# A layer of graph attention and two of directed graph convolution: the second low half ahead of a root, and the first passes in another order

## The chip, the cores and the metric

The kernel runs on one core of one Trainium2 chip. The metric is the device time of one execution in microseconds; the median of several runs is compared. The core's engines are TensorE (PE, matrix products), VectorE (DVE), ScalarE (ACT), GpSimd (POOL) and SyncE (SP, which here only issues DMAs).

## What is computed

The input x is 128 graphs of 64 nodes with 384 features, and adj 128 matrices of 64 x 64. Two residual blocks follow each other, cut here to what matters:

```python
# block 0: attention with 12 heads of 32 features
h = relu(layernorm(x))
q, k, v = h @ Wq + bq, h @ Wk + bk, h @ Wv + bv          # split into heads
s = q @ k.T / sqrt(32) + beta * adj;  s = where(adj > 0, s, -9e15)
x1 = x + softmax(s) @ v
# block 1: two layers (the first is called E in the kernel, the second F)
z = relu(layernorm(x1))
for r in (0, 1):
    a = softmax(z0 @ z0.T / sqrt(384)) * adj             # z0: this layer's input
    attn = a / (a.sum(-1) + 1e-10)
    c = (attn * upper) @ (z0 @ Wl.T + bl) + diag(attn) * (z0 @ Ws.T + bs) + (attn * lower) @ (z0 @ Wr.T + br)
    z0 = relu(layernorm(c) * g + b)
out = x1 + z0
```

## The kernel before, in words

The work is cut into 32 units of 4 graphs (256 nodes, two tiles of 128). To keep the accuracy of 32 bits, an operand of a product is split into two 16-bit halves, hi and lo (`hi = cast(x)`, `lo = x - hi`), and a product is three products: hi with lo, lo with hi, hi with hi.

A software pipeline runs over the units. Pass i does for unit i the attention block (`u0 = i`), for unit i-1 the first convolution layer (`uE`), for unit i-2 the second (`uF`), for unit i-3 the output (`uO`), and the normalisation of x for unit i+2. The passes -2 to 3 and 30 to 34 are written out one by one; passes 4 to 29 are one loop of the program. `is_first(u)` holds for unit 0 in the passes written out. Each engine has its own list of instructions, in the order in which its `body(i)` names them, and an engine does them strictly in that order; between engines semaphores keep the order. So an instruction that waits holds up all that is behind it on its engine, and a DMA on SP that waits for its data holds up the DMAs behind it.

What one pass does, as far as the change touches it:

- PE: keys and queries of unit i (54 products, L419, banks 0 to 2), values (18, L429), the transposition of c_E for the second layer (L411), the first products of the first layer with hT_E (36, L457, `weigh_sides`), the scores (72, L510), the similarities (L444), further products of the layers, `flip_attention` (L476), `attend` (96, L532), the rest of the layers, and `context` (L491).
- ACT: `relu_split` (z in 16 and in 32 bits from x1, L636 and L639), `query_key_hi` for three banks (L704), `norm_apply` of c_E (L614), values, `weigh_hi` (a cast of d_full, L649), `exp_scores` (two exponentials per tile, L694 and L696), the similarity's exponential, the scaling `attn` (L675).
- POOL: the addition of the value bias to the residual (L896), `weigh_lo` (L849), `subtract_max` (L872), `probabilities_lo` (p_nat, L880), `weigh_adjacency` (m_s and ea, L834 and L840), the addition that gives x1 (L936), the roots (`inverse_root`: four instructions of two columns, L814 to L825) and the low halves of z (`first_layer_lo`, z_nat, L866) and of the next attention input (`attention_input_lo`, h_nat, L858).
- DVE: low halves of q, k and v (L1068, L1074), the output y (L1090, L1094), `weigh_full` (a bank plus bias, L1034), `score_sums` and the maxima (L1053, L1059), `attention_sums` (easum, den, rden, L992 to L998), the division of attention's output (L1151, L1153), and the statistics for the four normalisations (L974, L978).
- SP: loads the residual (x_res), turns z_nat into hT_E and h_nat into hT_A and p_nat into pT (transposing DMAs), spreads q over the block-diagonal buffer qx_both (four DMAs), doubles v, loads adj, and stores x1.

The weights are loaded as nine matrices of 32 bits into buffers that are used for something else later (`w_landing`), and are split by ACT (w_hi, scaled by 16, L607) and DVE (w_lo, L963): matrices 0 to 2 (q, k, v) in pass -2, 3 to 5 (first layer) and 6 to 8 (second layer) in pass 0. SP issues the loads of 6 to 8 and those of six bias rows in pass 0 ahead of the transpositions of pT. POOL scales the bias rows by 16 (L922) in pass 0 behind `weigh_adjacency`'s place. The product with the weights 6 to 8 is first needed in pass 2.

Of the kernel before, what the change touches and what calls it, by code (L numbers as in the profile page):

```python
# [111 lines left out]
def build(nc, x, adj, weights, cols, rows, biases, beta, out):  # L112
    U = x.shape[0] // UG
    ctx = ExitStack()
    with ctx:
# [44 lines left out]
        x1_old = sb("x1_old", [P, T, D])  # L160
# [34 lines left out]
        def chunks_of(*bufs):  # L195
# [95 lines left out]
        def _(sp):  # L291
# [13 lines left out]
            for n in range(3):  # L305
# [6 lines left out]
                if n == 2:  # L312
                    sp.dma_start(x_res[:, :, :], x_rows(0)).then_inc(sem["xres_in"], 16)
                    load_adj0(0)
            def body(i):
                uE, uO, v = i - 1, i - 3, i - 1
                if live(i) and live(i - 1):
                    sp.wait_ge(sem["x1_saved"], due("x1_saved", i - 1))
                    sp.wait_ge(sem["z_hi"], due("z_hi", i - 1))
                    sp.wait_ge(sem["z_full"], due("z_full", i - 1))  # L320
                    sp.dma_start(x_res[:, :, :], x_rows(i)).then_inc(sem["xres_in"], 16)
                if live(uE):
                    if live(uE - 1):
                        sp.wait_ge(filled["DE"], nth("DE", uE - 1, 5))
                    sp.wait_ge(sem["z_hi"], due("z_hi", uE))
                    sp.wait_ge(sem["z_lo"], due("z_lo", uE))
                    sp.nop(nofuse=True)
                    sp.dma_start_transpose(hT["E"][:, :, :, :].rearrange("p c x (t n) -> p (c x t) n", t=T),
                                           z_nat[:, :, :, :, :].rearrange("p c x t d -> p (c x t d)"))\
                      .then_inc(sem["hE_turned"], 16)  # L330
                if live(i):
                    sp.wait_ge(sem["q_lo"], due("q_lo", i, 3))
                    sp.wait_ge(sem["q_hi"], due("q_hi", i, 3))
                    if is_first(i):
                        sp.wait_ge(zeroed, 1)
                    if live(i - 1):
                        sp.wait_ge(filled["S"], nth("S", i - 1, 3))
                    for j in range(HC):
# [27 lines left out]
                if is_first(i):  # L366
# [5 lines left out]
                    for n in range(6, 9):  # L372
                        load_weight(n)
# [825 lines left out]
```

## Time and profile before

| what | value |
|---|---|
| median of 3 runs | 1268.79 us (1267.3 to 1269.85) |
| the profiled execution's own time | 1265.7 us |
| its span, first to last instruction | 1264.1 us |
| PE busy | 1163.3 us (92%) |
| POOL busy | 1011.1 us (80%) |
| DVE busy | 949.5 us (75%) |
| ACT busy | 736.4 us (58%) |
| mean granted clock of TensorE | 0.973 |
| chain that ended last, share of PE | 87% |

The busy time of an engine is the sum over its instructions; register, branch and waiting instructions don't count. The chain that ended last is followed back from the last instruction: at each step to what released it, or to the instruction before it on its engine. "Issue" in it is time in which an engine waited for nothing that the profile shows. The clock is TensorE's granted clock as a part of full speed.

### The profile page before, as it was taken

How to read it: one execution, taken by the hardware profiler on the slowest of the kernel's cores; microseconds unless marked ns; L12 is line 12 of the kernel's file. 1: busy time of each engine (PE TensorE's matmuls, PEld its weight loads, DVE VectorE, ACT ScalarE, POOL GpSimd, SP SyncE). 2: the span in 40 equal slices, each digit the busy share in tenths (PEclk: the TensorE clock that was granted, in tenths of full speed). 3: DMA queues.
4: the chain of work that ended last, by engine and by line, in shares of the span. 5: the costliest groups of instructions: out<-in, count | busy, mean ns of one | idle time of the engine just before them, and what ended most of it. 6: DMA issues, size and time to landing. Idle time of an engine off the chain costs nothing.

```text
span 1264.1 us, 45450 instructions
## 1 busy us (share of the span) xinstructions
PE 1163.3 (92%) x16832; PEld 829.2 (66%) x16832; DVE 949.5 (75%) x2052; ACT 736.4 (58%) x1662; POOL 1011.1 (80%) x1271
## 2 busy tenths in 40 slices
PE   3259999999999999999999999999999999999774
PEld 2247776767777777677777776777777767777442
DVE  3645877778888787788887878888878778877643
ACT  3445565666565666566656565666565656664531
POOL 3556888898888888988888889888888898887743
PEclk9689999999999999999999999999999999999887
DMA  7665655566655555666564556665655566655211
GB/s 201 161 134 117 127 108 120 121 145 133 144 121 126 111 123 120 145 133 143 121 129 111 121 120 145 133 142 121 131 110 120 121 143 134 142 111 113 61 16 25
DMA packets 385404, 154.93 MB, mean 123 GB/s; under 512 B 340304, under 2 KB 377040, under 8 KB 385360
## 3 DMA queue, kind: packets, MB, share of 16 engines
q1 hardware_dynamic: 376656, 141.74, 50.4%
q0 software_dynamic: 8704, 12.58, 6.0%
q8 instruction: 29, 0.48, 0.2%
q14 instruction: 15, 0.12, 0.0%
HBM read 40.25 MB, written 25.17 MB: 52 GB/s over the span
## 4 chain that ended last, share of the span: by engine, by line
PE 87%; DVE 3%; POOL 3%; issue 2%; DMA 2%; ACT 1%; SPq 0%; POOLq 0%; DVEq 0%; ACTq 0%
PE bank L457 31%; PE bank L429 22%; PE bank L419 13%; PE bank L510 5%; PE bank L491 5%; PE bank L532 4%; PE bank L444 3%; PE bank L476 1%; PE bank L411 1%; DMA qx_both<-q_both 1%; DMA hT_E<-z_nat 1%; DVE c_F L1043 1%; DMA hT_A<-h_nat 0%; DVE c_E L1043 0%; POOL p_nat L880 0%
## 5 line engine op out<-in xcount | busy, mean ns | idle before, releaser
L1034 DVE TENSOR_TENSOR d_full<-bank,bias_rows 128x384 f32<-128x384 f32 x256 | 142.2, 555 | 117.6 <-PE bank L457 117.2
L457 PE MATMUL bank<-w_hi,hT_E 128*64 128x384 f16 x1536 | 208.7, 332 | 16.5 <-issue 11.4
L457 PE MATMUL bank<-w_hi,hT_F 128*64 128x384 f16 x1536 | 200.8, 330 | 0.0
L419 PE MATMUL bank<-hT_A,w_hi 128*128 128x256 f16 x1152 | 193.4, 275 | 0.0
L419 PE MATMUL bank<-hT_A,w_lo 128*128 128x256 f16 x576 | 158.9, 276 | 20.0 <-DMA hT_A<-h_nat 18.1
L849 POOL TENSOR_TENSOR d_half_E<-d_full,d_half_E 128x384 f16<-128x384 f32 x128 | 127.7, 1104 | 14.8 <-ACT d_half_E L649 14.5
L457 PEld LDWEIGHTS bank<-w_hi,hT_E 128*64 128x64 f16 x1536 | 98.9, 111 | 58.9 <-issue 33.9
L457 PE MATMUL bank<-w_lo,hT_E 128*64 128x384 f16 x768 | 133.7, 331 | 0.0
L457 PE MATMUL bank<-w_lo,hT_F 128*64 128x384 f16 x768 | 127.7, 328 | 0.3 <-issue 0.3
L849 POOL TENSOR_TENSOR d_half_F<-d_full,d_half_F 128x384 f16<-128x384 f32 x128 | 114.8, 916 | 12.2 <-ACT d_half_F L649 12.2
L457 PEld LDWEIGHTS bank<-w_hi,hT_F 128*64 128x64 f16 x1536 | 87.7, 110 | 54.8 <-issue 20.0
L419 PEld LDWEIGHTS bank<-hT_A,w_hi 128*128 128x128 f16 x1152 | 113.8, 99 | 13.8
L694 ACT ACTIVATE p_nat<-s 128x768 f16<-128x768 f32 x64 | 53.5, 837 | 115.4 <-POOL s L872 115.4
L880 POOL TENSOR_TENSOR p_nat<-s,p_nat 128x768 f16<-128x768 f32 x64 | 104.7, 1654 | 13.8 <-ACT s L696 13.4
L872 POOL TENSOR_TENSOR s<-s,s_max 128x768 f32<-128x768 f32 x64 | 104.7, 1827 | 4.9 <-DVE s_max L1059 4.9
L429 PE MATMUL bank<-w_hi,hT_E 128*128 128x384 f16 x384 | 104.9, 328 | 0.6 <-issue 0.6
L429 PE MATMUL bank<-w_hi,hT_F 128*128 128x384 f16 x384 | 104.7, 328 | 0.0
L649 ACT CAST d_half_E<-d_full 128x384 f16<-128x384 f32 x128 | 63.7, 529 | 67.2 <-DVE d_full L1034 67.2
L429 PE MATMUL bank<-w_hi,hT_A 128*128 128x384 f16 x384 | 98.8, 326 | 0.0
L866 POOL TENSOR_TENSOR z_nat<-z,z_nat 128x384 f16<-128x384 f32 x64 | 58.6, 915 | 50.3 <-ACT z L639 50.3
L896 POOL TENSOR_TENSOR x_res<-x_res,param_rows 128x768 f32<-128x768 f32 x32 | 58.2, 1818 | 49.3 <-DVE y L1094 48.2
L675 ACT ACTIVATE attn<-ea,rden 128x128 f32<-128x128 f32 x128 | 41.0, 390 | 92.0 <-POOL ea L840 72.3
(133 smaller groups left out, 3231.2 us busy)
## 6 DMA issues: line engine op xcount, KB each, us to landing
v_dup<-v_both SPq DMA_DIRECT2D x128, 198.0 KB, 5.5
x_ln<-x SPq DMA_DIRECT2D x32, 384.0 KB, 3.9
x_res<-x SPq DMA_DIRECT2D x32, 384.0 KB, 3.1
qx_both<-q_both SPq DMA_DIRECT2D x128, 96.0 KB, 2.3
out<-x_res SPq DMA_DIRECT2D x32, 384.0 KB, 2.5
out<-y POOLq DMA_DIRECT2D x32, 384.0 KB, 7.0
adj<-adj SPq DMA_DIRECT2D x64, 64.0 KB, 2.4
adjs<-adj SPq DMA_DIRECT2D x31, 128.0 KB, 4.1
```

The costliest lines, as they stand in the source:

```text
L419: last = nc.tensor.matmul(out_ap, wh[:, w, c, m * P:(m + 1) * P], h_[:, c, hh, node0:node0 + nodes], start=(n == 0), stop=(n == 3 * C - 1))
L429: last = nc.tensor.matmul(out_ap, h_[:, c, hh, t * P:(t + 1) * P], wh[:, w, c, :], start=(n == 0), stop=(n == 3 * C - 1))
L457: last = nc.tensor.matmul(out[side * N:(side + 1) * N, 0:D], h_[:, c, hh, at], wh[:, wround(r, which), c, :], start=(n == 0), stop=(n == 3 ...
L491: last = nc.tensor.matmul(ps(g, t)[own, 0:D], aT[:, ah, slot + t, own], d_half[stage_][:, t, gr, dh, :], start=(n == 0), stop=(n == 2))
L510: last = nc.tensor.matmul(dst, qx[qh][:, c * UG + graph, slot:slot + 2, :].rearrange("p h q -> p (h q)"), k_half[kh][:, c, graph * N:(grap ...
L649: nc.scalar.copy(d_half[stage_][:, t, gr, 0, :], d_full[:, of, gr, :])\
L849: nc.gpsimd.tensor_tensor(d_half[stage_][:, t, gr, 1, :], d_full[:, of, gr, :], d_half[stage_][:, t, gr, 0, :], ALU.subtract)\
L866: nc.gpsimd.tensor_tensor(z_nat[:, :, 1, t, :], z1[:, t, :].rearrange("p (c d) -> p c d", c=C), z_nat[:, :, 0, t, :], ALU.subtract).then_i ...
L872: nc.gpsimd.tensor_tensor(rows_of, rows_of, s_max[:, t, :].unsqueeze(2).to_broadcast([P, PAIRS * G, N]), ALU.subtract).then_inc(sem["s_sub ...
L880: nc.gpsimd.tensor_tensor(p_nat[:, t, :, 1:3, :], s[:, t, :, :].rearrange("p a (g k) -> p a g k", g=G), p_nat[:, t, :, 0:4:3, :], ALU.subt ...
L896: nc.gpsimd.tensor_tensor(x_res[:, :, :], x_res[:, :, :], param_rows[:, 0:1, :].to_broadcast([P, T, D]), ALU.add)\
L1034: nc.vector.tensor_tensor(dst, ps(g, 3 * t + which)[:, 0:D], bias_rows[:, r, which // 2, :], ALU.add)\
```

## The change

In every pass, POOL does both `first_layer_lo` instructions (the low halves of z, which SP's transposition of z_nat waits for) ahead of `inverse_root("E")`; before, the second stood behind that root. The other edits are in the passes written out:

- Pass 0: SP issues the two transpositions of pT ahead of the bias loads and of the weight loads 6 to 8. The splitting of these weights leaves pass 0 on ACT and DVE and stands in pass 1: on ACT behind `similarity_exp`, on DVE ahead of `attention_sums`. ACT's wait for all low halves of the weights moves from pass 1 to pass 2. POOL scales the bias rows at the start of pass 1.
- Pass 1: SP moves the queries (qx_both) first, then turns z_nat, then loads the residual; before it was the residual, z_nat, queries. ACT does all three `query_key_hi` ahead of `relu_split`. PE does the scores ahead of the first products with hT_E. `weigh_hi`, `weigh_lo` and `weigh_full` of the first layer's first tile stand behind the exponentials, the probabilities and the score sums.
- The unused buffer x1_old becomes w_space of 5 x 384 columns, and some weights land in it instead of in buffers that are now written earlier.

```diff
@@ late, last
-        late = chunks_of(*(b[:, :, :].rearrange("p t d -> p (t d)") for b in (c_s["E"], c_s["F"], x1_old, y, z1)))
+        late = chunks_of(*(b[:, :, :].rearrange("p t d -> p (t d)") for b in (c_s["E"], c_s["F"], y, z1, w_space)))
@@ last
-                         d_half["E"][:, :, :, :, :].rearrange("p t g x d -> p (t g x d)").bitcast(F32))
+                         w_space[:, 2:5, :].rearrange("p t d -> p (t d)"))
@@ SP
+                if is_first(uE):
+                    move_queries(i)
+                    turn_first_layer(uE)
+                    load_residual(i)
+                else:
+                    if live(i) and live(i - 1):
+                        load_residual(i)
+                    if live(uE):
+                        turn_first_layer(uE)
+                    if live(i):
+                        move_queries(i)
...
-                if is_first(i):
-                    for r in range(2):
...
-                    for n in range(6, 9):
-                        load_weight(n)
                 if joint_live(v):
...
                           .then_inc(sem["p_turned"], 16)
+                if is_first(i):
+                    for r in range(2):
...
+                    for n in range(6, 9):
+                        load_weight(n)
@@ PE
+                if is_first(uE):
+                    scores(i, u0)
+                    pe.wait_ge(w_lo_done, 6 * C)
                 if live(uE):
-                    if is_first(uE):
-                        pe.wait_ge(w_lo_done, 6 * C)
                     pe.wait_ge(sem["hE_turned"], due("hE_turned", uE))
                     pe.nop(nofuse=True)
                     weigh_sides(i, "DE", "E", 0, 0, range(G))
-                if live(u0):
+                if live(u0) and not is_first(uE):
                     scores(i, u0)
@@ ACT
+                if is_first(uE):
+                    query_key_hi(u0, 0)
+                    query_key_hi(u0, 1)
+                    query_key_hi(u0, 2)
                 if live(uE):
                     relu_split(uE)
...
                 if live(uF):
+                    if is_first(uF):
+                        act.wait_ge(w_lo_done, 9 * C)
...
+                if is_first(uE):
+                    weigh_hi("E", uE, 0)
                 if joint_live(v):
                     similarity_exp(v)
+                if is_first(uE):
+                    split_weights(range(6, 9))
@@ POOL
+                if is_first(uE):
+                    pool.wait_ge(bias_in, 96)
+                    nc.gpsimd.tensor_scalar(bias_rows[:, :, :, :], bias_rows[:, :, :, :], WS, None, ALU.mult)\
+                        .then_inc(bias_scaled, 1)
...
+                if is_first(uE):
+                    weigh_lo("E", uE, 0)
...
                     inverse_root("1", u0)
                     first_layer_lo(u0, 0)
+                    first_layer_lo(u0, 1)
                 if live(uE):
                     inverse_root("E", uE)
-                if live(u0):
-                    first_layer_lo(u0, 1)
@@ DVE
-                if is_first(uE):
-                    dve.wait_ge(bias_scaled, 1)
-                if live(uE):
+                if live(uE) and not is_first(uE):
                     weigh_full("DE", "E", 0, uE, 0, range(2))
...
                     score_sums(u0, 1)
+                if is_first(uE):
+                    dve.wait_ge(bias_scaled, 1)
+                    weigh_full("DE", "E", 0, uE, 0, range(2))
...
-                if is_first(u0):
-                    split_weights(range(6, 9))
                 if live(uF):
                     weigh_full("DF", "F", 1, uF, 0, range(3))
                     weigh_full("DF", "F", 1, uF, 1, (0,))
+                if is_first(uE):
+                    split_weights(range(6, 9))
                 if joint_live(v):
                     attention_sums(v)
```

## Rows read from the trace of the kernel before

**Rows 1.** Busy time by stretch: bounds, length, busy us (instructions) per engine, clock, DMA.

```profile
30.00:70.00 40.00, 14.51 (x240) 11.89 (x240) 23.47 (x41) 19.58 (x39) 21.33 (x21) 0.74 0.55 140
583.07:619.09 36.02, 35.88 (x526) 25.65 (x527) 28.96 (x64) 22.53 (x51) 31.14 (x39) 1.00 0.58 127
```

**Rows 2.** Waits of PE, 18 to 200 us: total us, times, longest.

```profile
PE bank L532 <- DMA pT<-p_nat: 22.2, 2, 21.3
```

**Rows 3.** Waits of PE, 200 to 1100 us.

```profile
PE bank L457 <- issue: 5.0, 22, 0.3
```

**Rows 4.** Waits of PE, 1100 to 1264 us.

```profile
PE bank L457 <- DMA hT_E<-z_nat: 2.6, 2, 2.1
...
PE bank L510 <- DMA qx_both<-q_both: 1.1, 1, 1.1
```

**Rows 5.** Timeline of SP, passes 0 and 1: start, duration, what.

```profile
39.24 1.32 SPq L369 DMA_DIRECT2D bias_rows<-biases  x2
...
47.49 5.05 SPq L389 DMA_TRANSPOSE pT<-p_nat  x2
```

**Rows 6.** Chain that ended last, 25 to 190 us: start, duration, what.

```profile
47.16 4.11 POOL bias_rows L922
...
55.81 4.31 DVE w_lo L963 x9
...
93.46 2.75 PE bank L532 x96
```

**Rows 7.** Timeline of POOL, passes 0 and 1.

```profile
38.73 3.81 POOL L880 TENSOR_TENSOR p_nat<-s,p_nat 128x768 f16<-128x768 f32 x2
...
69.74 1.78 POOL L858 TENSOR_TENSOR h_nat<-x_ln,h_nat 128x384 f16<-128x384 f32 x2
...
72.64 1.80 POOL L896 TENSOR_TENSOR x_res<-x_res,param_rows 128x768 f32<-128x768 f32 x1 [1.11 <-DMA x_res<-x]
...
82.62 1.47 POOL L872 TENSOR_TENSOR s<-s,s_max 128x768 f32<-128x768 f32 x1 [0.73 <-DVE s_max L1059]
...
85.97 3.42 POOL L880 TENSOR_TENSOR p_nat<-s,p_nat 128x768 f16<-128x768 f32 x2
```

**Rows 8.** Timeline of PE in pass 0 and of DVE in pass 1.

```profile
54.52 2.75 PE L532 MATMUL bank<-v_dup,pT 128*64 128x33 f16 x96 [21.34 <-DMA pT<-p_nat]
...
89.84 0.29 DVE L992 TENSOR_REDUCE easum<-m_s 128x2 f32<-128x128 f32 x1 [3.44 <-POOL m_s L834]
```

**Rows 9.** Instructions that write w_lo, 30 to 62 us: ns min/median/max, starts.

```profile
L963 DVE SCALAR_TENSOR_TENSOR w_lo<-d_half_F,w_hi x4: 553/554/558, 55.8 to 57.2; 128x384 f16<-128x384 f32 x4
...
L963 DVE SCALAR_TENSOR_TENSOR w_lo<-c_F,w_hi x2: 1984/1988/1991, 39.1 to 41.0; 128x384 f16<-128x384 f32 x2
```

**Rows 10.** Chain that ended last, 570 to 584 us.

```profile
573.22 6.00 PE bank L419 x54
...
582.15 0.66 PE bank L411 x6
582.81 0.27 issue
```

**Rows 11.** Timeline, 573 to 612 us: POOL, then ACT, then SP.

```profile
577.83 0.91 POOL L866 TENSOR_TENSOR z_nat<-z,z_nat 128x384 f16<-128x384 f32 x1
...
575.84 0.69 ACT L639 ACTIVATE z<-x_res,shift,rstd 128x384 f32<-128x384 f32 x1
...
578.02 1.30 ACT L614 ACTIVATE c_E<-c_E,shift_E,rstd_E 128x384 f32<-128x384 f32 x2
...
578.89 1.47 SPq L328 DMA_TRANSPOSE hT_E<-z_nat  x1
```

**Rows 12.** Transpositions into hT_E, 200 to 1100 us, issue to landing.

```profile
DMA to landing us min/median/max: 3.7/3.8/3.8
```

**Rows 13.** Chain that ended last, 1186 to 1200 us.

```profile
1194.63 3.77 DMA hT_E<-z_nat
1198.40 0.24 issue
```

More of the change, by code:

```diff
@@ L314, in _, with load_residual, turn_first_layer @@
                     load_adj0(0)
+            def load_residual(i):
+                sp.wait_ge(sem["x1_saved"], due("x1_saved", i - 1))
+                sp.wait_ge(sem["z_hi"], due("z_hi", i - 1))
+                sp.wait_ge(sem["z_full"], due("z_full", i - 1))
+                sp.dma_start(x_res[:, :, :], x_rows(i)).then_inc(sem["xres_in"], 16)
+            def turn_first_layer(uE):
+                if live(uE - 1):
+                    sp.wait_ge(filled["DE"], nth("DE", uE - 1, 5))
+                sp.wait_ge(sem["z_hi"], due("z_hi", uE))
+                sp.wait_ge(sem["z_lo"], due("z_lo", uE))
+                sp.nop(nofuse=True)
+                sp.dma_start_transpose(hT["E"][:, :, :, :].rearrange("p c x (t n) -> p (c x t) n", t=T),
+                                       z_nat[:, :, :, :, :].rearrange("p c x t d -> p (c x t d)"))\
+                  .then_inc(sem["hE_turned"], 16)
@@ new lines, in move_queries @@
+            def move_queries(i):
+                sp.wait_ge(sem["q_lo"], due("q_lo", i, 3))
+                sp.wait_ge(sem["q_hi"], due("q_hi", i, 3))
+                if is_first(i):
+                    sp.wait_ge(zeroed, 1)
+                if live(i - 1):
+                    sp.wait_ge(filled["S"], nth("S", i - 1, 3))
+                for j in range(HC):
+                    rows_j = slice(j * HD, (j + 1) * HD)
+                    sp.dma_start(qx_both[rows_j, :, j, :],
+                                 q_both[rows_j, :, :, :].rearrange("p x c (g q) -> p (x c g) q", q=N))\
+                      .then_inc(sem["qx_moved"], 16)
@@ L331, in body @@
-                if live(i):
-                    sp.wait_ge(sem["q_lo"], due("q_lo", i, 3))
-                    sp.wait_ge(sem["q_hi"], due("q_hi", i, 3))
-                    if is_first(i):
[L335 to L338, printed above, removed]
-                        rows_j = slice(j * HD, (j + 1) * HD)
-                        sp.dma_start(qx_both[rows_j, :, j, :],
-                                     q_both[rows_j, :, :, :].rearrange("p x c (g q) -> p (x c g) q", q=N))\
-                          .then_inc(sem["qx_moved"], 16)
+                if is_first(uE):
[9 more added lines that the diff above has]
+                        move_queries(i)
@@ L713, in body @@
                 u0, uE, uF, uO, v = i, i - 1, i - 2, i - 3, i - 1
+                if is_first(uE):
+                    query_key_hi(u0, 0)
+                    query_key_hi(u0, 1)
+                    query_key_hi(u0, 2)
                 if live(uE):
                     relu_split(uE)
-                if live(u0):
+                if live(u0) and not is_first(uE):
                     query_key_hi(u0, 0)
@@ L720, in body @@
                     norm_apply("E", uF, c_s["E"], c_s["E"], "zE")
+                if live(u0) and not is_first(uE):
+                    query_key_hi(u0, 2)
                 if live(u0):
-                    query_key_hi(u0, 2)
                     value_hi(u0, 0)
@@ L909, in body @@
                                                 hT["F"][:, c, 0, :], ALU.subtract).then_inc(sem["tF_lo"], 1)
-                if live(uE):
+                if live(uE) and not is_first(uE):
                     weigh_lo("E", uE, 0)
@@ L1107, in body @@
                     value_lo(u0, 1)
-                if is_first(uE):
-                    dve.wait_ge(bias_scaled, 1)
-                if live(uE):
+                if live(uE) and not is_first(uE):
                     weigh_full("DE", "E", 0, uE, 0, range(2))
```

35 lines of the change are left out of this document (6 added, 29 removed).

## The prediction

> **What bounds the kernel now.** I read the table by stretches first. In a pass in the middle (583 to 619 us) the tensor engine is busy 35.88 of 36.02 us, and POOL 31.14; in the stretch from 30 to 70 us it is busy 14.51 of 40 [rows 1]. So the middle is bound by matmuls, and what can be won there is only the tensor engine's idle time. The waits say where that lies. Before 200 us the longest wait is for the turned probabilities, 22.2 us in two, one of them 21.3 [rows 2]. Between 200 and 1100 us only one kind of wait is left: 22 of 0.3 us or less, 5.0 in all, each just ahead of the first product of hT_E [rows 3]. After 1100 us there are 2.6 us for the transfer hT_E and 1.1 for qx_both that this change touches [rows 4]. The changes aim at these places: a late transposition of pT in pass 0, a long chain in pass 1, and the transposition of z_nat in each pass.
>
> **Pass 0: probabilities turned ahead of the loads.** POOL has p_lo done at 38.73 + 3.81 = 42.54 us [rows 7]. SP issues the transposition at 47.49 only, as it stands behind six bias loads and nine weight loads, which it issues from 39.24 on [rows 5]. The change puts it ahead: issue of the second tile at 42.6. Before, from 47.49 to the first of the 96 products of attend, at 54.52, took 7.03 us, with the loads still in the DMA queues [rows 8]; in pass 1, from p_lo's end at 85.97 + 3.42 = 89.39 to attend at 93.46, it took 4.1 [rows 6, 7]. These are the bounds. The loads for v_dup are then still under way, so I take 4.6: attend(0) starts at 47.2, not 54.52.
>
> What was next on the path? Three things stood between attend and the end of pass 0: the product's banks waited for DVE, which sat in w_lo, 4.31 us for nine [rows 6]. That split leaves pass 0. The loads that move behind the transpositions are issued from about 45 to 54 us; they are needed at 75, so they cost nothing there. SP is free again at about 55.5, q of unit 1 is done at about 55.8: a near tie, and cover of over 3 us lies behind it (below).
>
> Chain from 47.2: attend 2.75 [rows 6]; the 54 products of q and k 6.00 [rows 10] and half a microsecond for the slow beginning: all keys at 56.4. The three pairs of ACT now all stand ahead of relu_split: +0.9, then relu_split, four activations of 0.69 that overlap a little [rows 11]: 2.5, so 59.8; the second z_lo 0.9: 60.7; attention_input_lo 1.78 [rows 7]: 62.5.
>
> **Pass 1: what is late next.** On POOL the scaling of the bias rows moves here: 4.11 us [rows 6], to 66.6. Its landing (six loads from 45 us on) hides behind the chain. Then the residual's addition, 1.80 [rows 7]: 68.4. Meanwhile qx_both is issued from 55.8 on and lands at about 62; scores ahead of hT_E's products give the maxima at about 65 and 67: 3.4 us of cover for SP. So POOL, not the scores, starts the next chain: from the first subtract_max to the end of p_lo took 6.8 us (82.62 to 89.39) [rows 7]; without its two waits 6.4, so p_lo at 74.8 and pT landed at 79. That is 14 us before 93.46. But it isn't what attend(1) will wait for. Ahead of it on PE stands flip_attention, and that hangs on DVE's easum, which now stands behind the nine w_lo of weights 6 to 8. ACT makes their w_hi behind the exponentials: exponentials, two casts of d_half and the similarity's exponential end some 6.6 us after 68.4, at 75.0. Nine w_lo take 4.31 us [rows 6], one in 0.475 as they follow each other, after a first w_hi of 0.5: 79.8 if nothing disturbs them.
>
> Something does. A w_lo takes 553 ns while POOL is idle, and 1984 to 1991 ns while POOL subtracts between tiles in the SBUF at 39 to 43 us [rows 7, 9]. Here POOL has four such instructions beside them (two d_lo, m_s, ea), to about 78.6. One w_lo passes per POOL instruction, five at 0.475 follow: 81.2. In pass 1 easum started at 89.84 [rows 8] and flip_attention was done 2.75 us later, where attend could have started; so attend(1) starts at 83.95 instead of 93.46 [rows 6]: **9.5 us**. Bounds: undisturbed, and pT 0.7 sooner, 11.7; with four w_lo at 1.99 and five at 0.475 from 75.4 on (85.8), 5.0. I take 9.5, nearest to the row in which POOL works beside them. The Trainium skill ("SBUF — State Buffer", section "Who interferes with whom") says that a DVE instruction with two SBUF inputs contends with a GpSimd instruction that reads SBUF, and that the shared pair is locked for the whole instruction; 553 against 1991 ns agrees. Without that rule the term would be 10.9.
>
> After attend(1) everything of pass 1 and 2 stands as before relative to it, so the shift is kept.
>
> **Every pass: the second z_lo ahead of root E.** In the pass at 575 us ACT's second z ends at 575.84 + 0.69 = 576.53. POOL does root E first, z_lo at 577.83 + 0.91 = 578.74, and SP issues hT_E at 578.89 [rows 11]; with the median of 3.8 us to the landing [rows 12] that gives 582.7. Where the product plainly waits for that transfer, at 1198, it starts 0.24 after the landing [rows 13]: 582.93 here; it started at 583.07, 0.27 after the last transposition on PE [rows 10]. So I read the idle time that the trace calls issue as the end of this transfer, a photo finish. In 25 passes from 222 to 1088 us the gaps sum to 5.4 us (0.14 to 0.28 each; the view counts the 22 largest, 5.0) [rows 3]. The change starts z_lo at 576.6: the issue comes 1.2 us sooner, more than the gap. An unhindered handover overlaps by up to 0.07, so the term is 5.4 to 7.1; I take **6.4**. From below: nothing, if the gap is the price of the handover itself.
>
> What it costs: root E starts at 577.5, not 576.5; ACT's c_E then ends at about 580.2, instead of 578.02 + 1.30 [rows 11]. PE first reads it at 582.15 [rows 10], so 1.9 us of cover. Root F behind both moves by 0.1. SP's qx issue waits for q_lo at about 579.2 and for hT_E's issue, and becomes earlier.
>
> The same order pays more where a wait ends with it: in pass 3 a gap of 1.0 us ahead of hT_E's products, in pass 2 0.9 ahead of the scores (SP issues qx behind hT_E), pass 4 0.3: **2.2**. At the end: 0.6 of the 2.6 us for hT_E at 1124, the 1.1 us for qx_both and 0.1 beside it at 1161 [rows 4]; and at 1194.63 the issue, which waited for z_lo behind root E [rows 13], comes 1.8 us sooner, while the root that c_E needs is 0.35 later, leaving 1.6. Together **3.4**.
>
> **Sum.** 9.5 + 6.4 + 2.2 + 3.4 = 21.5 us. The profiled execution took 1265.7 us (span 1264.1), so 1244.2 for such a one; the median of the three runs, 1268.79, stands 3.1 above it, and I carry that over: 1268.8 - 21.5 = **1247** us.
>
> **Rivals.**
> A, the start pays less: the w_lo wait longer for POOL, or the transpositions among v_dup's traffic take 7 us as before, or the bias scaling lands later on POOL. For it: 1991 ns per w_lo [rows 9]. Against: only four POOL instructions stand beside them. The start gives 2 to 5 instead of 9.5, the rest 12: 1268.8 - 12 - 3.5 = 1253.
> B, the gap of 0.2 us per pass isn't the transfer. For it: the trace names no releaser [rows 3]. Against: 3.8 + 0.24 after the issue meets the start within 0.14 us [rows 10 to 13]. It takes 6.4 off: 1253.5.
> C, slower: root E becomes late in each pass. Should z_lo's own wait and the delay of c_E pass the 1.9 us of cover, every pass pays the excess at the transposition of c_E on PE; from an excess of 0.7 us in 30 passes it outweighs the 21.5. At 1.0 us: 1268.8 - 21.5 + 30 = 1277. Against: ACT's z is done at 576.53 [rows 11], just when the root began, so z_lo waits for nothing and c_E keeps its cover.
> D, the reordering of the first passes does nothing, as its work only trades places (bias scaling and weight split come back in pass 1 in full): 1268.8 - 12 = 1257. For it: both stand on the path there. Against: from 42.54 to 54.52 us the tensor engine only waited for the transposition [rows 2, 8].
>
> **Chances.** The forecast (1243 to 1251) 0.66, A 0.14, B 0.10, D 0.06, C 0.04. A measurement of this kernel can tell 0.2% (2.5 us) from no change; all but C lie beyond it: faster 0.94, within 0.02, slower 0.04. The range reaches over A, B and D: 1240 to 1258.
>
> **What would show it.** Attend(0) at about 47 us, attend(1) at about 84, with flip_attention ahead of it waiting for ACT's attn, and DVE's w_lo of over 1 us beside POOL until 81. POOL's bias scaling at 62 to 67. In the middle a period of 35.8 instead of 36.1 us, no idle time ahead of hT_E's products, hT_E issued about 5 us before them instead of 4.2. Wrong would be: an attend(1) after 89, a middle period still of 36.1, or idle time ahead of c_E's transposition.

## The result, and the profile after

The changed kernel takes 1258.54 us (median of 4 runs, 1256.92 to 1258.79), the kernel before on the same chip 1268.05 (4 runs, 1266.75 to 1269.85): a ratio of 0.9921, 95% interval 0.9904 to 0.9939. That is 9.5 us less, where 21.5 were forecast; the time lies 0.5 us above the upper end of the range. The profiled execution took 1256.92 us (span 1255.3, against 1264.1 before). I compare it with the profiled execution before (1265.7): 8.8 us of difference.

The table by stretches, for the same two stretches as [rows 1] (bounds, length, then busy us and instructions of PE, its weight loads, DVE, ACT and POOL, granted clock, share of DMA, GB/s):

```profile
30.00:70.00 40.00, 22.28 (x397) 18.49 (x399) 28.08 (x50) 16.87 (x33) 25.75 (x24) 0.83 0.87 195
583.00:619.00 36.00, 35.70 (x524) 24.93 (x522) 28.98 (x63) 22.36 (x51) 31.10 (x40) 1.00 0.58 121
```

The start has 7.8 us more of tensor work in the same 40 us, at a granted clock of 0.83 instead of 0.74. In the middle there is less of it: 35.70 busy in 36.00 us, against 35.88 in 36.02. The waits of the tensor engine, first 18 to 200 us, then 200 to 1100, then 1100 to 1256 (us in total, times, longest), answer to [rows 2 to 4]:

```profile
PE bank L546 <- DMA pT<-p_nat: 13.2, 1, 13.2
PE bank L490 <- ACT attn L690: 12.5, 1, 12.5
...
PE bank L458 <- POOL hT_F L934: 2.3, 10, 0.3
PE bank L471 <- DMA hT_E<-z_nat: 1.5, 4, 0.5
PE bank L471 <- issue: 0.4, 2, 0.3
...
PE bank L425 <- ACT c_E L629: 12.4, 2, 6.3
PE bank L458 <- POOL hT_F L934: 5.1, 1, 5.1
PE bank L505 <- DVE aT L1034: 1.5, 1, 1.5
PE bank L471 <- DMA hT_E<-z_nat: 0.5, 1, 0.5
```

(L471 is the old L457, L458 the old L444, L425 the old L411, L546 the old L532, L490 the old L476.) The wait for pT in pass 0 fell from 21.3 to 13.2 us and the wait for pT in pass 1 (0.9) is gone. In its stead flip_attention, which stands ahead of attend(1), waits 12.5 us for attn; before it was 5.1. In the middle the many waits ahead of hT_E's products are nearly gone, but ten new ones stand ahead of the similarity of stage F, for POOL's low halves of hT_F. At the end 2.6 + 1.1 us have become 0.5; the waits for c_E and hT_F there were 12.1 and 5.0 before.

Where the 8.8 us come from is read off the start of the first hT_E product of each pass. On PE after the change (start, duration, line, operands):

```profile
211.03 0.35 PE L471 MATMUL bank<-w_hi,hT_E 128*64 128x384 f16 x2
...
1083.42 0.35 PE L471 MATMUL bank<-w_hi,hT_E 128*64 128x384 f16 x2
```

These are the starts in pass 5 and in pass 29. Between them lie 24 passes of the loop, 5 to 28: 872.4 us, 36.35 a pass. Before, the same products stood at 222.13 and 1088.34: 866.2 us, 36.09 a pass. So:

- up to the end of pass 4 the changed kernel gained 222.13 - 211.03 = 11.1 us;
- in the 24 passes of the middle it lost 6.2 again;
- from there to the end it gained 3.9 (8.8 - 4.9).

The question is therefore not why the start gave less, but why the swap, meant to win 0.2 us a pass in the middle, cost 0.26.

**What became longer in the middle.** POOL, pass by pass, before and after the change. First before (572 to 586 us), start, duration, what, and in brackets the idle time ahead and its releaser:

```profile
575.41 0.91 POOL L866 TENSOR_TENSOR z_nat<-z,z_nat 128x384 f16<-128x384 f32 x1 [1.59 <-ACT z L639]
576.52 0.23 POOL L814 TENSOR_SCALAR ve_E<-mv_E 128x2 f32<-128x2 f32 x1 [0.19 <-DVE mv_E L978]
...
579.69 2.10 POOL L858 TENSOR_TENSOR h_nat<-x_ln,h_nat 128x384 f16<-128x384 f32 x2
583.44 1.82 POOL L896 TENSOR_TENSOR x_res<-x_res,param_rows 128x768 f32<-128x768 f32 x1 [1.64 <-DVE y L1094]
```

Then after, the same stretch of a pass:

```profile
566.74 0.92 POOL L888 TENSOR_TENSOR z_nat<-z,z_nat 128x384 f16<-128x384 f32 x1 [1.59 <-ACT z L654]
567.93 0.91 POOL L888 TENSOR_TENSOR z_nat<-z,z_nat 128x384 f16<-128x384 f32 x1 [0.28 <-ACT z L654]
568.81 0.23 POOL L836 TENSOR_SCALAR ve_E<-mv_E 128x2 f32<-128x2 f32 x1
...
571.12 2.10 POOL L880 TENSOR_TENSOR h_nat<-x_ln,h_nat 128x384 f16<-128x384 f32 x2
574.87 1.82 POOL L922 TENSOR_TENSOR x_res<-x_res,param_rows 128x768 f32<-128x768 f32 x1 [1.65 <-DVE y L1116]
```

Before, POOL idles 0.19 us here for the mean of root E, which comes from the tensor engine's contexts through DVE: a sign that the tensor engine was late and POOL had time to spare. After, it idles 0.28 for ACT's second z. That z hangs on POOL's own root 1, some 3 us earlier, and on nothing of the tensor engine. The root E, which used to fill that time, now stands behind. From the first z_lo to the residual 8.03 us have become 8.13, and the spare time is gone.

The waits of POOL over the 24 passes. Before (222 to 1088 us):

```profile
POOL x_res L896 <- DVE y L1094: 39.5, 24, 1.6
POOL z_nat L866 <- ACT z L639: 38.3, 24, 1.6
POOL p_nat L880 <- ACT s L696: 11.8, 24, 0.5
POOL ve_E L814 <- DVE mv_E L978: 6.9, 24, 0.4
```

After (211 to 1083 us):

```profile
POOL z_nat L888 <- ACT z L654: 45.1, 48, 1.6
POOL x_res L922 <- DVE y L1116: 39.5, 24, 1.6
POOL p_nat L902 <- ACT s L711: 11.8, 24, 0.5
```

The three waits that stay (for y, for the first z, for s) are the same to 0.1 us, and I read them as round trips: POOL hands over, ACT or DVE works, POOL goes on. A fourth, for the mean of root 1, is 5.6 us before and after. Of the listed waits only the one for mv_E, 6.9 us, was time that POOL had left over. It is 0 now, and the wait for z grew by 6.8 us (48 waits instead of 24).

Besides, POOL's small instructions of root 0 and 1 became longer. After the change, over the same 24 passes (busy us, mean ns | idle before):

```profile
L842 POOL TENSOR_TENSOR rstd<-ve,half_power 128x2 f32<-128x2 f32 x48 | 36.8, 766 | 0.0
L839 POOL TENSOR_SCALAR neg_mean<-mv 128x2 f32<-128x2 f32 x48 | 14.4, 299 | 3.8
L836 POOL TENSOR_SCALAR ve<-mv 128x2 f32<-128x2 f32 x48 | 12.7, 264 | 7.7 <-DVE mv L1000 5.6
```

They add up to 63.9 us. Before they were 34.4, 13.5 and 10.7: 58.6. The 5.3 us more are 0.22 a pass. Root 0 stands beside DVE's mask of the scores in both kernels; what changed is the phase, by about 0.2 us. Before, its first instruction starts 0.21 to 0.36 us ahead of the mask, and in all but one of the 24 passes only the negated mean grows, to 0.29 to 0.38 us. After, it starts 0.03 to 0.08 us ahead in 22 of 24 passes: in 13 of them the variance and the negated mean take 0.37 and 0.48 us, in the other nine rstd takes 0.98 instead of 0.72. Two passes of the changed kernel, one of the 13 and the one that shows no growth:

```profile
592.60 0.37 POOL L836 TENSOR_SCALAR ve<-mv 128x2 f32<-128x2 f32 x1
593.05 0.48 POOL L839 TENSOR_SCALAR neg_mean<-mv 128x2 f32<-128x2 f32 x1
...
665.57 0.22 POOL L836 TENSOR_SCALAR ve<-mv 128x2 f32<-128x2 f32 x1
665.87 0.22 POOL L839 TENSOR_SCALAR neg_mean<-mv 128x2 f32<-128x2 f32 x1
```

From one addition to the residual (L922) to the next, the first of these passes takes 36.48 us (574.87 to 611.35), the second 36.06 (647.82 to 683.88). The four waits above are the same in both. So the wait for the second z alone used up what POOL had left over and no more: such a pass lasts as long as before. What goes beyond it comes with the longer small instructions.

**Theory G.** A loop of POOL, ACT and DVE without the tensor engine in it had 36.09 - 0.29 = 35.80 us before (0.29 is 6.9 / 24). The swap adds 0.28 (the second z no longer hidden), which makes 36.08, and 0.22 (the longer small instructions): 36.30, which is more than the tensor engine's path of 36.09 and close to the 36.35 measured. By this theory POOL became what sets the middle. **Rival T**: the transposing transfer sets it. It took 4.1/4.6/5.0 us from issue to landing after (min/median/max), against 3.7/3.8/3.8 before [rows 12].

### The profile page after: what moved, and what is told of

Same layout as the page of the kernel before. It is cut to its first block and busy times, and to the rows that moved or that the text cites. A ratio compares the mean times of both kernels' runs of the same rounds, so it can differ in the third digit from the quotient of the medians.

```text
span 1255.3 us, 45449 instructions
## 1 busy us (share of the span) xinstructions
PE 1166.0 (93%) x16832; PEld 822.6 (66%) x16832; DVE 959.2 (76%) x2052; ACT 732.9 (58%) x1662; POOL 1019.8 (81%) x1271
## 5 line engine op out<-in xcount | busy, mean ns | idle before, releaser
L471 PE MATMUL bank<-w_hi,hT_E 128*64 128x384 f16 x1536 | 206.9, 331 | 3.9 <-DMA hT_E<-z_nat 2.0
L471 PE MATMUL bank<-w_hi,hT_F 128*64 128x384 f16 x1536 | 200.7, 329 | 0.0
L471 PE MATMUL bank<-w_lo,hT_E 128*64 128x384 f16 x768 | 130.2, 329 | 0.0
L471 PE MATMUL bank<-w_lo,hT_F 128*64 128x384 f16 x768 | 127.7, 328 | 0.3 <-issue 0.3
L471 PEld LDWEIGHTS bank<-w_hi,hT_E 128*64 128x64 f16 x1536 | 93.1, 111 | 49.2 <-issue 20.3
L471 PEld LDWEIGHTS bank<-w_hi,hT_F 128*64 128x64 f16 x1536 | 87.6, 110 | 54.9 <-issue 20.0
L433 PEld LDWEIGHTS bank<-hT_A,w_hi 128*128 128x128 f16 x1152 | 113.5, 99 | 13.5
L922 POOL TENSOR_TENSOR x_res<-x_res,param_rows 128x768 f32<-128x768 f32 x32 | 58.2, 1818 | 50.5 <-DVE y L1116 48.2
```

Source lines behind the costliest of these rows:

```text
L433: last = nc.tensor.matmul(out_ap, wh[:, w, c, m * P:(m + 1) * P], h_[:, c, hh, node0:node0 + nodes], start=(n == 0), stop=(n == 3 * C - 1))
L471: last = nc.tensor.matmul(out[side * N:(side + 1) * N, 0:D], h_[:, c, hh, at], wh[:, wround(r, which), c, :], start=(n == 0), stop=(n == 3 ...
L922: nc.gpsimd.tensor_tensor(x_res[:, :, :], x_res[:, :, :], param_rows[:, 0:1, :].to_broadcast([P, T, D]), ALU.add)\
```

## The experiments

### The two parts alone

First passes alone (the loop's order as before):

```
-                    first_layer_lo(u0, 1)
                 if live(uE):
                     inverse_root("E", uE)
+                if live(u0):
+                    first_layer_lo(u0, 1)
```

> The edits of the first passes alone (probabilities turned ahead of the later loads, weight split and queries of the second unit first); the low half of root 0 stays behind root E in every pass. Theory G (the every-pass swap costs what it gives: +6.2 us over the 25 middle passes against 2.0 in passes 2 to 4 and 3.9 at the end, about nothing in sum): 1268.05 - 9.0 = 1259, range 1256 to 1262. Rival S (the start is worth less than its 9.0 in the trace and the swap is a true gain of 3 us or more): 1262 or more. Rival C (the swap is a true loss): under 1256.

Measured: 1256.98 us (5 runs), ratio 0.9908 [0.9894, 0.9923]: 11.0 less than before, and 1.6 less than with both parts, which the two intervals can't tell apart. The middle is at 36.09 us a pass ((1076.85 - 210.63) / 24). Rival S falls.

The swap alone is the same edit the other way round, in the kernel before.

> The swap in every pass alone, the first passes in the old order. Theory G: passes 2 to 4 give 2.0, the middle loses 6.2, the end gives 3.9: 1268, range 1266 to 1270. Rival S (swap is a gain): 1265 or less. Rival C: 1271 or more. In the trace theory G wants the period of the middle passes at 36.3 to 36.4 us against 36.09 before, and GpSimd with no wait for the mean of root E.

Measured: 1266.75 us (12 runs), ratio 0.9990 [0.9978, 1.0003]: 1.2 us less than before, which can't be told from nothing. The trace shows why it is nothing: the middle takes 36.44 us a pass (218.03 to 1092.48), 8.2 us more in 24 passes, while 4.1 are gained up to pass 5 and 4.2 at the end. The waits of the tensor engine in it, 200 to 1080 us:

```profile
PE bank L444 <- POOL hT_F L908: 2.7, 12, 0.3
```

It is the same new wait on POOL as with both parts. So the loss belongs to the swap, not to the edits of the first passes.

### Where the swap pays and where it costs

The new order in the passes written out at both ends, the old one in the loop:

```
                     first_layer_lo(u0, 0)
+                    if isinstance(i, int):
+                        first_layer_lo(u0, 1)
                 if live(uE):
                     inverse_root("E", uE)
+                if live(u0) and not isinstance(i, int):
+                    first_layer_lo(u0, 1)
```

> The changed kernel, with the new order (low half ahead of root E) only in the passes written out at the start and the end, and the old order inside the loop. Theory G: the loss of the middle goes, the gains of passes 2 to 4 and of the end stay: 1258.5 - 6.2 = 1252, range 1250 to 1255. Rival D (the middle lengthens because the start now delivers work in another phase, or because of the edits in the first passes, not because of the swap): 1257 to 1260.

Measured: 1250.84 us (4 runs), ratio 0.9859 [0.9842, 0.9876]. It beats both kernels: 7.7 us less than the changed one, as theory G expected (1250 to 1255). The first hT_E product stands at

```profile
209.66 0.35 PE L471 MATMUL bank<-w_hi,hT_E 128*64 128x384 f16 x2 [0.28 <-DMA hT_E<-z_nat]
...
1075.73 0.35 PE L471 MATMUL bank<-w_hi,hT_E 128*64 128x384 f16 x2 [0.25 <-issue]
```

which is 36.09 us a pass again. Against the first passes alone (1256.98) it is 6.1 us less. The only difference between these two is the swap in the passes written out, so that is what the swap is worth there; the prediction had 2.2 + 3.4 = 5.6. The profiled executions show it in place: from attend(1) to pass 5 the swap gives 2.3 us (126.5 us instead of 128.8), and from pass 29 to the end 3.4 (173.5 us instead of 176.9).

### Filling the wait

Root E in two: its variance and negated mean ahead of the second z_lo, rstd and shift behind it.

```
+                if live(uE):
+                    root_first_half("E", uE)
                 if live(u0):
                     first_layer_lo(u0, 1)
                 if live(uE):
-                    inverse_root("E", uE)
+                    root_second_half("E", uE)
```

> The changed kernel with root E cut in two on GpSimd: its first two small instructions (variance and negated mean) ahead of the second low half, the rstd and shift behind it. Theory G says that in the middle GpSimd is on a loop with ScalarE and VectorE and that it idles 0.28 us in every pass for ScalarE's second high half: two instructions of 0.25 to 0.3 us fill the wait, so the middle passes go from 36.35 to about 36.1 us: 25 x 0.25 = 6, 1252, range 1249 to 1255. Rival T (the lengthening is the transfer of the transposed tile, 4.6 us instead of 3.8): this puts the transfer no earlier, and the time stays or rises by the delay of the low half, 1258 to 1265.

Measured: 1251.27 us (4 runs), ratio 0.9866 [0.9849, 0.9883]; 7.3 us less than the changed kernel, 36.15 us a pass (209.47 to 1077.04). Its POOL lines over these 24 passes:

```profile
L905 POOL TENSOR_TENSOR z_nat<-z,z_nat 128x384 f16<-128x384 f32 x48 | 44.2, 921 | 38.3 <-ACT z L654 38.3
...
L853 POOL TENSOR_SCALAR ve_E<-mv_E 128x2 f32<-128x2 f32 x24 | 5.4, 224 | 2.5 <-DVE mv_E L1020 1.9
```

The wait for z is back at 38.3 us. Two instructions of 0.23 us put where POOL idled are worth a whole 0.2 us a pass, though the second z_lo comes about 0.1 us later behind the first than in the changed kernel. By rival T that should have cost; but the transfer took only 4.3 us here (median), so this run alone does not decide against T.

### POOL shorter, in both kernels

The value bias is added to the residual over 1 of the 384 columns only; the kernel leaves that bias out for the other columns. This takes POOL's instruction from 1820 to 193 ns in each pass. In the changed kernel:

```
-    nc.gpsimd.tensor_tensor(x_res[:, :, :], x_res[:, :, :],
-                            param_rows[:, 0:1, :].to_broadcast([P, T, D]), ALU.add)
+    nc.gpsimd.tensor_tensor(x_res[:, :, 0:1], x_res[:, :, 0:1],
+                            param_rows[:, 0:1, 0:1].to_broadcast([P, T, 1]), ALU.add)
```

> The changed kernel in which GpSimd adds the value bias to the residual over 1 of its 384 columns only (the kernel leaves out that bias for the other columns), which shortens GpSimd's work in a pass by about 1.7 us. Theory G (GpSimd's loop with ScalarE and VectorE sets the middle's 36.35 us): the middle falls to the tensor engine's own period near 35.8, 25 x 0.55 = 14: 1245, range 1240 to 1249. Rival T (the transfer of 4.6 us sets it): 1255 or more.

Measured: 1243.08 us (4 runs), ratio 0.9804 [0.9776, 0.9832], 15.5 less than the changed kernel. The first hT_E products:

```profile
206.80 0.35 PE L471 MATMUL bank<-w_hi,hT_E 128*64 128x384 f16 x2
...
1066.15 0.35 PE L471 MATMUL bank<-w_hi,hT_E 128*64 128x384 f16 x2
```

That is 35.81 us a pass, each of the 24 within 0.01, and no wait of the tensor engine between them. The transposition of z_nat still takes 4.4 us to land in this kernel. A transfer of that length does not keep the passes from the tensor engine's own 35.81. And it took 4.3 us both with root E in two (36.15 us a pass) and in the kernel with root 0 earlier, below (36.36). So rival T falls.

The same edit in the kernel before:

> The kernel before with the same piece left out (value bias added over 1 of 384 columns only; the bias of the others is left out). Theory G: before, GpSimd had 0.29 us a pass to spare and the path tensor engine - mean of root E - root E - low half - transfer set the pass at 36.09; shortening GpSimd's work off that path gives at most a little: 0 to 4 us, 1264 to 1268. Rival P (GpSimd set the pass already before): 6 us or more, 1262 or less.

Measured: 1268.74 us (10 runs), ratio 1.0008 [0.9992, 1.0024]: nothing, with the same 36.08 us a pass (221.84 to 1087.65). Its POOL line for root E:

```profile
L814 POOL TENSOR_SCALAR ve_E<-mv_E 128x2 f32<-128x2 f32 x24 | 5.4, 224 | 15.5 <-DVE mv_E L978 15.5
```

POOL waits longer for the mean of root E, 15.5 us instead of 6.9, and the pass stays as it was. One and the same cut of 1.6 us in POOL's work is worth nothing before the change and 0.54 us a pass after it. This pair is the clearest proof that the change moved the bound from the tensor engine's handover to POOL. It also shows what the forecast of the middle was worth: with the short POOL the swap takes 36.08 to 35.81, 6.5 us in 24 passes, where the prediction had 6.4. (The two kernels differ in the first passes too, but those edits alone left the middle at 36.09.)

### Taking root 0 away from the mask

```
+                if live(i + 2):
+                    inverse_root("0", i + 2)
                 if live(uF):
                     weigh_lo("F", uF, 0)
-                if live(i + 2):
-                    inverse_root("0", i + 2)
```

> The changed kernel with GpSimd's root 0 issued ahead of the weighing of low half F, 0, out of the stretch where VectorE runs its mask. Theory K (the small instructions of root 0 and 1 are longer by 0.22 us a pass because they run beside VectorE's work on the shared memory port): the middle falls by up to 25 x 0.22 = 5 us, 1253 to 1256. Rival N (the lengthening follows them to the new place, or the low half of F comes later and that is on the loop): 1258 to 1262.

Measured: 1256.25 us (4 runs), ratio 0.9912 [0.9884, 0.9940], 2.3 less than the changed kernel but with 36.36 us a pass in the middle (209.28 to 1081.85): no change there. What there is comes from the start of this execution (attend(1) at 82.3 us), where profiles scatter by up to 2.6 us; the ratios of the two kernels can't be told apart. The time lies between the two expectations, so the trace has to decide. Its POOL lines over the 24 passes tell where the 0.22 us went:

```profile
L871 POOL TENSOR_TENSOR d_half_F<-d_full,d_half_F 128x384 f16<-128x384 f32 x96 | 92.1, 988 | 0.0
...
L842 POOL TENSOR_TENSOR rstd<-ve,half_power 128x2 f32<-128x2 f32 x48 | 34.4, 717 | 0.0
...
L839 POOL TENSOR_SCALAR neg_mean<-mv 128x2 f32<-128x2 f32 x48 | 10.8, 226 | 3.8
L836 POOL TENSOR_SCALAR ve<-mv 128x2 f32<-128x2 f32 x48 | 10.8, 224 | 7.7 <-DVE mv L1000 5.6
```

The small ones are cured (56.0 us instead of 63.9), but the low halves of F, which now stand beside the mask, took 92.1 us instead of 85.8. That is rival N's account: the collision moved along.

### The start: what attend(1) waits for

In the changed kernel DVE's nine low halves of the weights hold up the attention sums. Two edits test this. First, ACT's high halves ahead of the exponentials of pass 1:

```
+                if is_first(uE):
+                    split_weights(range(6, 9))
                 if live(u0):
                     exp_scores(u0, 0)
```

(and its old place emptied).

> The changed kernel with ScalarE's share of the weight split (its four high halves) ahead of the exponentials of pass 1 instead of behind them. Theory W: attend(1) waits for the denominator sum of VectorE, which waits behind the low halves of the weights, and those wait for ScalarE's high halves; given earlier, attend(1) starts near 81.5 instead of 84.4 us and the time falls by 2 to 3 us: 1255.5 to 1256.5. Rival X (the exponentials of pass 1 are then what comes late): the same or up to 3 us more, 1258 to 1261.

Measured: 1257.61 us (4 runs), ratio 0.9914 [0.9886, 0.9942], 0.9 less than the changed kernel, from which the ratios can't tell it: theory W's gain of 2 to 3 us did not come. The high halves did move, but DVE is in order: behind its statistics it comes to the low halves at 72.5, and now they start right beside POOL's subtractions. DVE in this kernel:

```profile
72.50 5.44 DVE L985 SCALAR_TENSOR_TENSOR w_lo<-d_half_F,w_hi 128x384 f16<-128x384 f32 x4
77.86 2.07 DVE L985 SCALAR_TENSOR_TENSOR w_lo<-hT_F,w_hi 128x384 f16<-128x384 f32 x2
79.85 1.48 DVE L985 SCALAR_TENSOR_TENSOR w_lo<-w_space,w_hi 128x384 f16<-128x384 f32 x3
```

Three microseconds of earlier start became 0.9 us of earlier end. Second, DVE's nine instructions at the end of pass 1:

```
-                if is_first(uE):
-                    split_weights(range(6, 9))
                 if joint_live(v):
                     attention_sums(v)
 ...
                     norm_stats("F", uF, c_s["F"], "c_readyF")
+                if is_first(uE):
+                    split_weights(range(6, 9))
```

> The changed kernel with VectorE's nine low halves of the weights (4.3 + 1.0 + 1.5 us in pass 1) issued at the end of pass 1 instead of ahead of the attention sums. Theory W2: what attend(1) waits for is the denominator, queued behind these nine instructions, which end at 81 to 82 us; without them the denominator waits for GpSimd's masked exponentials alone, ready at 78.2, and attend(1) starts near 80.5 instead of 84.4: 3 to 4 us less, 1254.5 to 1255.5. Rival X2: the nine instructions at the end of pass 1 hold up the query low halves of pass 2 by 3 us, and the gain is given back there: 1257 to 1260.

Measured: 1254.12 us (5 runs), ratio 0.9889 [0.9869, 0.9909], 4.4 less than the changed kernel. The tensor engine in this kernel:

```profile
78.64 0.66 PE L490 MATMUL bank<-ident,attn 128*128 128x128 f32 x2 [6.13 <-ACT attn L690]
79.23 0.66 PE L546 MATMUL bank<-v_dup,pT 128*64 128x33 f16 x18
...
97.50 0.35 PE L471 MATMUL bank<-w_hi,hT_E 128*64 128x384 f16 x2 [0.42 <-DVE k_lo L1090]
...
102.60 0.20 PE L524 MATMUL bank<-k_hi,qx_both 128*128 128x64 f16 x1 [1.99 <-DMA qx_both<-q_both]
```

Both sides were right in part: attend(1) starts 5.2 us sooner (79.23 against 84.42), and in pass 2 the tensor engine waits 2.4 us that it did not wait in the changed kernel, as the low halves of queries and keys come late. By pass 5 3.7 us are left (207.32 against 211.03).

This edit was then laid on the two kernels that beat both.

> The kernel with the old order inside the loop (1250.84) and the nine low halves of the weights at the end of pass 1. If both act on separate stretches, as theories G and W2 say: 1250.8 - 3.5 = 1247.3, range 1246 to 1249. By rival X2: 1250 to 1253.

Measured: 1250.01 us (5 runs), ratio 0.9862 [0.9839, 0.9886], against 1250.84 without it.

> The kernel with root E cut in two (1251.27) and the nine low halves of the weights at the end of pass 1: 1251.3 - 3.5 = 1247.8, range 1246 to 1250. By rival X2: 1251 to 1254.

Measured: 1250.49 us (4 runs), ratio 0.9867 [0.9844, 0.9890], against 1251.27. Both times only 0.8 us by the medians and nothing by the ratios (0.9859 and 0.9866 without it), so the edits do not add as expected; the four kernels can't be told apart at their scatter. The profile of the first shows where the gain goes in that execution: it is 2.2 us ahead in pass 5 (207.50 against 209.66) and still in pass 30. Then the tensor engine waits 2.4 us ahead of the stage-F products at 1120.3 (against 1.4), and behind that wait its granted clock is 0.51 from 1120.6 to 1124.0 us, the level of 1.2 GHz; the kernel without the edit has 1.00 there. The pass takes 39.97 instead of 37.37 us. Of these 2.6 us 1.0 is the wait, and half of 3.4 us at half the clock, 1.7, is my estimate for the rest. I have no run that repeats this.

### The mask somewhere else

On top of the last kernel, the mask behind the low half of the turned attention:

```
-                if live(i + 1):
-                    mask(i + 1)
                 if live(uE):
                     weigh_full("DE", "E", 0, uE, 1, (0,))
                 if joint_live(v):
                     attention_lo(v)
+                if live(i + 1):
+                    mask(i + 1)
```

> Root E cut in two and the weights' low halves at the end of pass 1 (1250.49), and with them VectorE's two mask instructions of each pass issued behind its low half of the turned attention instead of ahead of a residual sum. Theory K (root 0's small instructions on GpSimd, 62.7 us in 24 passes against 58.5 in the kernel before, lose 0.2 us a pass beside the mask, and this is on GpSimd's loop): the middle falls from 36.1 to 35.9 us and the time to 1246 to 1249. Rival N (as in the run with root 0 ahead: the collision only moves to the next GpSimd instruction, here the residual of the first layer): 1249.5 to 1252.

Measured: 1274.31 us (6 runs), ratio 1.0053 [1.0034, 1.0072]: 23.8 us slower than without it, outside what either theory said. The collision with root 0 is cured, its three kinds of instruction are back at 225 to 720 ns. But DVE in the new place:

```profile
600.95 1.00 DVE L1121 TENSOR_SCALAR madd<-adj 128x256 f32<-128x256 f32 x1
601.99 1.02 DVE L1124 SCALAR_TENSOR_TENSOR madd<-adj,beta_col,madd 128x256 f32<-128x256 f32 x1
```

These two took 0.29 and 0.48 us in the old place. Now they stand beside POOL's low halves of 0.9 us, and behind them DVE's normalisation of the attention's output waits, for which POOL waits. POOL over the 24 passes:

```profile
L976 POOL TENSOR_TENSOR x_res<-hT_full,x_res 128x384 f32<-128x384 f32 x48 | 47.0, 1001 | 27.9 <-DVE hT_full L1194 27.9
```

A new wait of 1.16 us a pass on POOL gives a pass of 37.09 us (209.39 to 1099.64) instead of 36.13: 0.96 a pass, 23 us in 24. POOL's listed waits grow by 1.11 us a pass in all and its busy time shrinks by 0.17, which gives 0.95. The theory of the loop fits this once the wait is known, but it did not foretell the wait; I had only asked what the mask collides with, not who is queued behind it.

### All runs beside each other

The middle is the mean of passes 5 to 28, each kernel's own profile. The ratio is the one to the kernel before, run beside it; that kernel's own median lay between 1267.4 and 1268.6 us from one group of runs to another, so ratios compare better than medians.

| Kernel | median us | ratio | us a pass in the middle |
|---|---|---|---|
| before | 1268.05 | 1 | 36.09 |
| changed | 1258.54 | 0.9921 | 36.35 |
| first passes alone | 1256.98 | 0.9908 | 36.09 |
| swap alone | 1266.75 | 0.9990 | 36.44 |
| old order in the loop | 1250.84 | 0.9859 | 36.09 |
| root E in two | 1251.27 | 0.9866 | 36.15 |
| POOL shorter, changed kernel | 1243.08 | 0.9804 | 35.81 |
| POOL shorter, kernel before | 1268.74 | 1.0008 | 36.08 |
| root 0 earlier | 1256.25 | 0.9912 | 36.36 |
| high halves earlier | 1257.61 | 0.9914 | 36.39 |
| low halves of the weights later | 1254.12 | 0.9889 | 36.40 |
| the same, old order in the loop | 1250.01 | 0.9862 | 36.10 |
| the same, root E in two | 1250.49 | 0.9867 | 36.13 |
| the same, and the mask later | 1274.31 | 1.0053 | 37.09 |

## Why the prediction was right and wrong

**Right: the start.** pT was issued from 39.76 us on, attend(0) started at 45.48 (47.2 forecast), flip_attention waited for ACT's attn, attend(1) started at 84.42 (83.95 forecast). The gain of 9.0 us (93.46 - 84.42) stands for the 9.5 of the sum. DVE's w_lo beside POOL took 4.28 us for the first four, 1.07 each, and the nine ended at 82.2 (81.2 forecast). DVE in pass 1, after the change:

```profile
75.62 4.28 DVE L985 SCALAR_TENSOR_TENSOR w_lo<-d_half_F,w_hi 128x384 f16<-128x384 f32 x4 [4.79 <-ACT w_hi L622]
79.82 1.01 DVE L985 SCALAR_TENSOR_TENSOR w_lo<-hT_F,w_hi 128x384 f16<-128x384 f32 x2
```

The first passes alone gave 11.0 us. Rivals A and D are out. That attend(1) came within half a microsecond is in part luck: POOL was done with the bias rows at 64.94, 1.7 us sooner than forecast, and then waited 2.28 us for the residual, whose load the change puts behind the queries and z_nat (SP issues it at 61.48). The prediction had nothing for that wait. Then w_lo ended 1.0 us late, and from easum to attend(1) it took 2.3 us, not 2.75.

**Right: passes 2 to 4 and the end.** 2.0 of 2.2 us (9.0 gained at attend(1), 11.1 in pass 5), and 3.9 of 3.4. Together 5.9; by the medians of the two runs with the old order in the loop 6.1, by their profiles 5.7. (The 1.0 us in pass 3 the profile before puts down to DVE's k_lo and not to the transfer; it is gone after the change all the same.)

**Right as a mechanism, but no gain: the gap is the transfer.** With z_lo ahead of root E the 22 waits of 0.2 us on hT_E became six, 1.9 us in all, and the handover from the last transposition to the first product fell from 1.03 to 0.89 us a pass: 3.4 us over the middle, of the 6.4 forecast. The transfer also took 0.8 us longer. So it was not rival B: in the changed kernel with the short POOL no wait at all is left ahead of these products. But two other places on the tensor engine grew: the step up to the similarity of stage F, which waits for POOL's hT_F (0.59 to 0.82 us a pass, 5.4 us), and the context of stage E, which waits for POOL's d_lo (1.07 to 1.23, 3.7 us).

**Wrong: what the middle is bound by.** The failed step is the sentence that "the middle is bound by matmuls", with POOL's 31.14 of 36.02 us taken as cover, and the step that followed from it: that root F and the rest of POOL's work move "by 0.1" was right as a size (8.03 to 8.13 us), but it was put at no cost. I asked only whether root E's own reader, c_E's transposition, had cover (1.9 us: it had; c_E shows no wait in the middle). I didn't ask how long POOL's own loop is. It is POOL's busy time plus the round trips it starts itself: (39.5 + 38.3 + 11.8 + 5.6) / 24 = 4.0 us a pass, which no earlier tensor engine shortens. What it had left over was one wait alone, 0.29 us a pass for mv_E. The swap spent 0.28 on the second z, which used that up, and 0.22 on longer small instructions of POOL; the prediction had a term for neither. Instead of +6.4 the middle gave -6.2, and that is the whole miss: 21.5 - 12.6 = 8.9, against 8.8 between the profiles.

**Rival C** had the right sign and the right kind, POOL's work late in each pass, but at the wrong place. It put the price on c_E, and let itself be refuted by "z_lo waits for nothing". z_lo waits 0.28 us: its z ends at 567.86, while POOL is free at 567.66. Before, that instant was filled by root E.

**The trace's scatter.** The starts of the kernels with the same first passes differ by up to 2.6 us (attend(1) from 81.8 to 84.4 us). In the profile after the change POOL waited 2.28 us for the load of x_res, in five others 0.4 to 1.0. That and the scatter of the medians may account for the 1.5 us by which the gain from the old order in the loop (7.7) exceeds what its middle gives (24 x 0.26 = 6.2); this is not shown.

## What to carry to other kernels

An engine at 86% busy can be the bound. Subtract from its period only the waits whose releaser hangs on the engine that you think is the bound; waits on work that it started itself are a part of its loop. Here that left 0.29 of 4.9 us. Anything that adds more than this per pass costs time: an instruction put ahead of an input that is only just due took 0.28 of it, and 0.22 for lengthened neighbours turned the gain into a loss. If an instruction must be moved forward to a place where it waits, put small independent ones into the wait; and move it only in the passes in which its consumer waits, if the passes at the ends differ from the loop.

## What the runs showed of the hardware

- Collisions between DVE and POOL reach the smallest instructions: POOL's variance and negated mean on 128x2 take 224 ns alone, 264 and 299 in the mean over roots 0 and 1 of the changed kernel, and 370 and 480 in the pass in which root 0 begins 0.04 us ahead of the mask (592.60 us). DVE's mask takes 0.29 and 0.48 us in one place and 0.93 and 1.02 beside POOL's low halves, its denominator on 128x4 867 ns in the mean before and 1095 after. The Trainium skill ("SBUF — State Buffer", section "Who interferes with whom") says that the shared pair is locked for the whole instruction and that issue order, not the shape, decides who blocks. The traces agree in that the instructions hold each other up and that tenths of a microsecond between their starts decide how long; who holds the pair no view shows. The runs show besides that moving one side (two runs) only moved the collision to the next pair.
- The transposing transfer into hT_E took 3.8 us when SP issued it 2.1 us after the 384 KB load of x_res, and 4.6 when it followed 0.9 us after that load (itself 3.1 us to its landing before, 3.6 after). Part of what an earlier issue gives is paid back in the transfer; that the load is the reason is not shown by a run of its own.
